# Two bfloat16 products of 8 columns ahead of layer one of each 256-row expert step

### Which function is being tuned?

```python
# 3327 tokens of width 512, fp32; 8 experts, top 2
x = x + elu((A_hat @ layernorm(x)) @ w)                 # A_hat: normalised 3327 x 3327 adjacency
xf = layernorm(x)
gate_weights = softmax(relu(xf @ gw1 + gb1) @ gw2 + gb2)
top_w, top_idx = top_k(gate_weights, 2); top_w = softmax(top_w)
for e in range(8):
    h = gelu(xf @ we1[e] + be1[e])                      # 512 -> 1024, layer one
    y = h @ we2[e] + be2[e]                             # 1024 -> 512, layer two
    out = out + combine[:, e:e+1] * y
x = x + out
```

### What was edited?

`step` puts two products ahead of `hidden`, behind the wait for the split rows of the step. They multiply the constant 128x128 bfloat16 tile `upper` by eight columns of `ones_bf` into the first eight columns of bank 0. Nothing reads that result; the next transposes write over it.

```diff
     def step(st, nxt=None):
         pe.wait_ge(xe_lo_done, st.row + tiles_of(st.small))
         if st.small:
             hidden_small(st)
         else:
+            for _ in range(2):
+                pe.matmul(bank[0][:, 0:E], upper[:, :], ones_bf[:, 0:E], start=True, stop=True)
             for k in range(HC):
                 hidden(st, k)
```

### What did one profiled run look like?

The page is one execution under the profiler, slowest core; times in us unless marked ns, Lnnn a source line. Parts: engine busy times, 40 slices in busy tenths (PEclk is TensorE's granted clock), DMA queues, the critical chain, the costliest instruction groups (busy, mean ns, idle before and its releaser), DMA issues.

```text
span 1335.3 us, 21802 instructions
## 1 busy us (share of the span) xinstructions
PE 1305.0 (98%) x7401; PEld 1132.9 (85%) x7401; DVE 846.3 (63%) x1545; ACT 731.6 (55%) x1166; POOL 380.1 (28%) x462
## 2 busy tenths in 40 slices
PE   6999999999999999999999999999999999999996
PEld 5788878888888888878889998988989889898995
DVE  6555455554456544567676767768677686776863
ACT  6788842323223232244645656757677576765772
POOL 3333222221122211234323223313323233223221
PEclk9999999999999999999999999999999999999998
DMA  9999855544455544367619757385834877742231
GB/s 353 375 386 391 305 197 135 135 104 123 130 126 135 132 98 131 98 183 213 190 17 297 217 145 219 64 252 145 257 70 89 248 213 194 221 136 47 64 56 24
DMA packets 128036, 230.79 MB, mean 173 GB/s; under 512 B 21040, under 2 KB 59696, under 8 KB 127968
## 3 DMA queue, kind: packets, MB, share of 16 engines
q1 hardware_dynamic: 105888, 175.34, 42.3%
q0 software_dynamic: 22080, 54.58, 16.7%
HBM read 257.63 MB, written 30.96 MB: 216 GB/s over the span
## 4 chain that ended last, share of the span: by engine, by line
PE 81%; DVE 4%; ACT 1%; issue 1%; DMA 1%; POOL 0%; SPq 0%; DVEq 0%; ACTq 0%; POOLq 0%
PE bank L1452 26%; PE bank L1454 25%; PE bank L1453 25%; PE bank L1573 2%; PE bank L1489 1%; PE bank L1510 1%; DMA a_raw<-adj_t_in 1%; PE bank L1601 1%; DVE w_lo L1229 0%; DVE h_lo L1265 0%; DVE a_lo L1065 0%; ACT bank L956 0%; DVE hot L1132 0%; DVE stat L1090 0%; ACT w_hi L929 0%
## 5 line engine op out<-in xcount | busy, mean ns | idle before, releaser
L1452 PE MATMUL bank<-zs,a_hi 128*128 128x512 f32 x676 | 268.2, 397 | 1.9 <-DVE zs L1058 1.2
L1454 PE MATMUL bank<-zs,a_lo 128*128 128x512 f32 x676 | 264.2, 391 | 0.0
L1453 PE MATMUL bank<-zs,a_hi 128*128 128x512 f32 x676 | 263.2, 389 | 0.0
L1452 PE MATMUL bank<-xe_hi,w_hi 128*128 128x256 f32 x832 | 234.1, 281 | 1.1 <-DVE xe_lo L1242 0.7
L1454 PE MATMUL bank<-xe_hi,w_lo 128*128 128x256 f32 x832 | 233.6, 281 | 0.0
L1453 PE MATMUL bank<-xe_lo,w_hi 128*128 128x256 f32 x832 | 233.6, 281 | 0.0
L773 POOL DMA_INDIRECT out_rows<-y_sb,list_r x51 | 90.7, 1778 | 414.9 <-DVE y_sb L1260 389.6
L939 ACT ACTIVATE w_hi<-w_raw 128x1024 fp32r<-128x1024 f32 x124 | 129.5, 1062 | 127.2 <-PE bank L1454 124.1
L1235 DVE TENSOR_TENSOR w_lo<-w_raw,w_hi 128x1024 fp32r<-128x1024 f32 x124 | 150.4, 1221 | 71.3 <-ACT w_hi L939 70.9
L1065 DVE TENSOR_TENSOR a_lo<-a_raw,a_hi 128x512 fp32r<-128x512 f32 (+1 forms) x182 | 116.8, 648 | 123.2 <-ACT a_hi L904 122.4
L904 ACT ACTIVATE a_hi<-a_raw 128x512 fp32r<-128x512 f32 (+1 forms) x182 | 108.3, 597 | 154.7 <-PE bank L1454 137.3
(11 more groups left out here) (218 smaller groups left out, 2122.9 us busy)
## 6 DMA issues: line engine op xcount, KB each, us to landing
w_raw<-we_in SPq DMA_DIRECT2D x248, 512.0 KB
row_in<-adj_in SPq DMA_DIRECT2D x52, 832.0 KB, 7.0
a_raw<-adj_t_in SPq DMA_DIRECT2D x156, 256.0 KB, 3.3
x_in<-x_in SPq DMA_DIRECT2D x52, 256.0 KB, 5.2
be_sb<-be_in POOLq DMA_DIRECT2D x31, 256.0 KB, 5.8
out_rows<-x_in POOLq DMA_DIRECT2D x26, 256.0 KB, 3.9
xln<-x_n POOLq DMA_DIRECT2D x26, 256.0 KB, 4.7
a_raw<-adj_t_in SPq DMA_DIRECT2D x26, 128.0 KB, 3.8
```

The costliest lines, as they stand in the source:

```text
L1452: pe.matmul(dst, a_h, b_h, start=start, stop=False)
L1453: pe.matmul(dst, a_h, b_l, start=False, stop=False)
L1454: return pe.matmul(dst, a_l, b_h, start=False, stop=stop)
```

### How fast was the old version?

| | before |
|---|---|
| time, median of 3 (lowest to highest) | 1334.52 us (1333.74 to 1334.74) |
| the profiled execution's own time | 1336.93 us |
| its span in the trace | 1335.3 us |
| granted TensorE clock, mean | 0.997 |
| PE busy | 1305.0 us, 98% |
| PE weight loads busy | 1132.9 us, 85% |
| VectorE, ScalarE, GpSimd busy | 63%, 55%, 28% |

### Faster or slower?

The kernel needs nearly the same time, 0.28% less.

| | before | after |
|---|---|---|
| time, median (lowest to highest), 6 runs each | 1334.38 us (1333.74 to 1335.85) | 1330.57 us (1329.68 to 1332.36) |
| ratio, 95% interval | | 0.9972 [0.9962, 0.9982] |
| the profiled execution's own time | 1336.93 us | 1331.02 us |
| its span in the trace | 1335.3 us | 1328.2 us |
| granted TensorE clock, mean | 0.997 | 0.996 |

The change made the kernel 3.8 us faster (2.4 to 5.1 us by the interval), 0.28%. The forecast was 1328 us, 6.7 us faster by its sum.

A forecast was written before the change was run, and what follows sets the result against it. TensorE was taken to bound the kernel; 0.42 us saved less 0.14 us added gives 0.28 us a step, times 24 is 6.7 us, so 1334.5 - 6.7 = 1327.8 us, predicted as 1328 us, range 1325.5 to 1334.

The forecast's parts named there:

- That TensorE bounds these steps: Expert steps: TensorE has 81% of the span in the chain of waits, so changes to its stream go straight to the end.
- The saving: Layer one of each 256-row step: 96 products, each 4.4 ns quicker, 0.42 us saved per step.
- the insertion: Ahead of layer one: two products about 0.06 us, longer first distance 0.08 us, together 0.14 us added per step.
- The reason given for it: Array's weight path: fp32 transposes leave it slow, bfloat16 products reset it; 0.1177 us against 0.1133 us per product.
- one quick stretch of 24 distances: Middle of a layer one, behind five bfloat16 products of `ranks`: 2.72 us, 0.1133 us each, against 0.1177 us ordinarily.
- The term that was mis-sized: All 24 steps: net 0.28 us each, taken as 6.7 us off the kernel's time.
- The strongest way to the other side: Layer one: no quicker rate from two bfloat16 products, only 24 x 0.14 = 3.4 us added, 1337.9 us; slower had chance 0.13.

### Why was the forecast right, and where its reason was wrong?

**The main cause.** The kernel became faster because the 96 products of 256 columns in layer one of an expert step pass at 0.1134 us each, from the fifth on, instead of 0.1178 us when the two bfloat16 products stand right ahead of them. Before the change they followed straight upon layer two's float32r products of 512 columns, and stayed at 0.1178 us through the whole layer. The granted clock was 1.00 in the stretches of either rate, the level of 2.4 GHz, so the clock isn't the reason. Per 256-row step this gives 0.27 us net, 23.11 us against 22.84 us, on the engine that bounds the kernel, 24 times.

**That TensorE bounds these steps** held. Of what its stream gained, the waits took back 0.4 us, once, where it came too early to split values.

**The saving was read from another place of the same trace, and that held.** The kernel before had five bfloat16 products in the middle of one layer one, and behind them the rate was already 0.1133 us, beside 0.1177 us in an ordinary one. For the insertion the forecast took 0.06 us for two products and 0.08 us for the longer first distance behind them; the trace after has 0.06 us and 0.09 us. Net 0.28 us a step was forecast, 0.27 us came. Layer two is unchanged: 512-column products pass at 0.227 us in either kernel.

**The reason given for it was wrong.** The forecast said that the fp32 transposes leave TensorE's weight path slow, that bfloat16 products reset it, and that the next layer one, behind transposes, is slow again. In the program the transposes stand ahead of layer two, and layer two lies between them and the next layer one. With two 8-column float32r products in the place of the bfloat16 ones the rate was 0.1134 us as well, and the time 1331.8 us against 1335.2 us before. With 128-column bfloat16 products it was 0.1134 us, and 1330.5 us. With no product at all, only a wait that lets the array run empty, it was 0.1133 us, though the wait cost as much as it gave (1334.9 us). And with the bfloat16 products behind the transposes, but with layer two between them and layer one, it was 0.1178 us, and the kernel 2.0 us slower than before; with only six products of layer two between, 0.1178 us and 4.9 us slower. So the pair has to stand directly ahead of the series, it may be bfloat16 or float32r, and the old rate comes back with no transposes in between. One part of the reason survives: two short products in plain fp32 did not bring the quick rate (0.1178 us in the trace, and the four timed runs had 1343.9 to 1346.9 us, 11.3 us slower at the median). The sum used the measured rate and the place, and not the reason; that is why the number held all the same.

**Part of it was luck.** The forecast took one quick stretch of 24 distances as a sign of what every later layer would do. In all 24 layers of the one trace after, it did, and all six timed runs after (1329.7 to 1332.4 us) lie below every run of the kernel before (1333.45 us at least). But the same traces have places where a break ahead of such products didn't bring the quick rate. In the first layer one, which is the same code in all eight kernels, the last 24 products behind a wait had 0.1135 us in five traces and 0.118 us in three, the kernel after among them; and the first 72, behind a stop of 1.1 us, had 0.1133 us in seven and 0.1178 us in one. The gate's products, also float32r with 256 columns and another 128x128 weight each, had 0.1200 us both behind a stop of 0.70 us and directly behind products of 512 columns. So "an interruption brings the quick rate" is more than these runs show.

**The term that was mis-sized** is what the steps' gain is worth in the time. 6.7 us was forecast and 3.8 us measured, with an interval of 2.4 to 5.1 us. From the third step's layer one to the last product the trace shows 5.7 us: 24 times 0.27 us, less the 0.4 us of one longer wait and about 0.05 us at each of six places where a 128-row step lies between. A further 1.2 us or so lies outside the profiled span: the time beyond the span was 1.5 to 1.7 us in all 33 timed runs of the kernel before and all 10 of the one with the bare stop; of the 39 runs of the six kernels whose TensorE program has added products, 16 had 2.7 to 3.6 us and the others 1.5 to 1.9 us. The forecast's sum had no term for this. Its cause is open; no experiment was made on it.

**The strongest way to the other side**, the insertion without the rate, 1337.9 us, didn't come about in this kernel. It is what a kernel showed that had the same two products ahead of layer two instead of layer one: 1337.2 us.

**What stays open** is the mechanism in the array. Behind a pair or a stop the first distance is long (0.20 us), and the weight load of the first product starts only 0.02 to 0.03 us ahead of it, where in the kernel before it ran 0.23 us ahead. But this doesn't decide the rate: behind plain fp32 products it is the same, and the rate is then the old one. Nor does the overlap tell the rates apart: further on, each weight load starts 0.11 to 0.12 us ahead of its product at either rate, as finely as the trace shows it. What the eight traces do show is that within a stretch without a break the rate, once it has settled by the sixth product, doesn't change.

The Trainium skill ("TensorE: Matmul & The Clock Gate", section "Back-to-back issue gap") gives N / 2.4 + 2.5 ns between the starts of isolated products at the full clock, by which an estimate for 256 columns is 109 ns, and says that in a stream of loads and products both set the spacing. In this case's traces the distances, 113 and 118 ns, lie above that estimate; whether the loads are the reason, no run here shows. The same page (Part 3, "The mechanism") says that TensorE pulls a weight load ahead of products in flight when it goes to a row group that doesn't conflict or to the background weight buffer, and in its list of what overlaps, that a load overlaps products in flight only when its row group differs. Here loads of the full 128x128 tile last 0.19 us and start every 0.113 us, each while the product before still runs (0.28 us). That fits the first sentence and differs from the second, and the measurement decides.

### What carries over to other kernels?

Compare the distances between starts of the same form of product in different places of one trace, not the mean duration: a 4% difference at the same granted clock is a gain to look for, and where it already occurs it can be priced. Read every such place before you name a reason: this kernel's trace before the change already had a quick stretch behind a bare stop (0.1133 us), which bfloat16 products had no part in, and an old-rate stretch behind fp32 products that weren't transposes (0.118 us). In this kernel, where 96 float32r products of 256 columns followed straight upon others of 512, two short bfloat16 products right ahead of them cost 0.15 us, so by an estimate they pay from some 35 products on (0.15 us / 4.4 ns); six products further ahead they were only a cost, and plain fp32 ones didn't help. Since the gate's products kept 0.1200 us behind a stop, measure it in your own series. When the expected gain is half a per cent, single waits and what lies beyond the span can keep a good part of it: here 6.7 us was forecast and 3.8 us came.

### What did the runs show of the hardware that was not expected?

- Products of one form have two steady distances at a granted clock of 1.00: 0.1133 and 0.1178 us for layer one's 256 columns in float32r, and a series of 96 keeps one of them from the sixth product on. The gate's products, of the same form, had a third, 0.1200 us. Layer two's products of 512 columns had 0.227 us in its 256-row steps, with the pair ahead of layer two as without it.
- The same code behind the same wait had 0.1135 us in five traces and 0.118 us in three, so what stands ahead isn't all that sets the rate.
- A stop until the array is empty costs 0.26 us more than a direct handover (0.49 against 0.23 us), while two 8-column bfloat16 products cost 0.06 us and gave the same rate in these 24 layers.
- Two 8-column products cost 0.06 us in bfloat16, 0.14 us in float32r and 0.37 us in plain fp32, where each was issued as two.
- The time beyond the profiled span, 1.6 us and constant in the kernel before, was up to 3.6 us in kernels that differ only by two added TensorE products a step.
